# One column of ones in place of sixteen in the sums of keys times values, and a new order of calls

### Which function is being tuned?

```python
def _linear_attention(q, k, v):
    qp = jax.nn.elu(q) + 1.0
    kp = jax.nn.elu(k) + 1.0
    kv = jnp.einsum('bshd,bshm->bhmd', kp, v)
    ksum = jnp.sum(kp, axis=1)
    z = 1.0 / (jnp.einsum('blhd,bhd->blh', qp, ksum) + EPS_ATTN)
    return jnp.einsum('blhd,bhmd,blh->blhm', qp, kv, z)
```

### What does the change do?

Sums now multiplies 129 columns, the values and one column of ones. Masked becomes two VectorE calls: one masks the 128 columns of the values, the other multiplies the 16 mask columns of the heads by the one column of sums, read from PSUM as a scalar per partition. Beside this, the orders of calls of ScalarE, GpSimd, VectorE and TensorE are changed in some 60 places, all of the same kind: neighbouring calls trade places by one to a few positions. No call other than those of masked is added or removed. The two functions, and three examples of the new order (ScalarE, VectorE, TensorE):

```diff
--- before.py
+++ after.py
@@ -545,16 +545,14 @@
                 if i == 0:
                     less_w2_means(0)
                 key_exps(C, i, 0)
+                query_exps(C, i, 0)
                 transposed(B, i, 1)
-                query_exps(C, i, 0)
+                key_exps(D_, i, 0)
                 relu(A, i, 0, 0)
-                key_exps(D_, i, 0)
                 relu(A, i, 0, 1)
+                relu(B, i, 0, 0)
                 query_exps(D_, i, 0)
                 att_transposed(C, i, 0)
-                if i == 0:
-                    less_wo_means(1)
-                relu(B, i, 0, 0)
                 relu(B, i, 0, 1)
                 squares(A, i, 3)
                 if i == 0:
...
@@ -1140,7 +1141,9 @@
             def masked(b, i, l):
 
                 dve.wait_ge(b.s_linps.sem, b.s_linps.value(i, 2 * l + 1))
-                dve.tensor_tensor(b.kv[:, :], b.ps[:, 1, 0:VW], headmask, ALU.mult).then_inc(b.s_kv.sem, 1)
+                dve.tensor_tensor(b.kv[:, 0:D], b.ps[:, 1, 0:D], headmask[:, 0:D], ALU.mult)
+                dve.tensor_scalar(b.kv[:, D:VW], headmask[:, D:VW], b.ps[:, 1, D:D + 1], None, ALU.mult)\
+                    .then_inc(b.s_kv.sem, 1)
 
             def divided(b, i, l):
 
...
@@ -1333,46 +1336,46 @@
             modulation(3)
             modulation(4)
             move(A, 0, 1)
+            scale(C, 0, 1)
             move(B, 0, 1)
-            low(2)
             scale(D_, 0, 1)
-            scale(C, 0, 1)
             for i in range(STEPS):
+                if i == 0:
+                    low(2)
+                    low(3)
                 low_part(D_, i, 0)
-                if i == 0:
-                    low(3)
                 low_part(C, i, 0)
                 low_part(A, i, 1)
                 positive_keys(C, i, 0)
+                positive_queries(C, i, 0)
                 low_part(B, i, 1)
-                positive_queries(C, i, 0)
                 masked(C, i, 0)
                 positive_keys(D_, i, 0)
                 divided(C, i, 0)
-                move(A, i, 2)
                 positive_queries(D_, i, 0)
                 masked(D_, i, 0)
+                move(A, i, 2)
                 move(C, i, 1)
                 divided(D_, i, 0)
+                scale(A, i, 3)
                 if i == 0:
                     low(4)
-                scale(A, i, 3)
                 move(B, i, 2)
                 low_part(A, i, 2)
                 move(D_, i, 1)
                 low_part(C, i, 1)
                 scale(B, i, 3)
+                positive_keys(A, i, 1)
                 if i == 0:
                     low(5)
-                positive_keys(A, i, 1)
                 low_part(B, i, 2)
                 positive_queries(A, i, 1)
                 masked(A, i, 1)
                 if i + 1 < STEPS:
...
@@ -1690,7 +1694,7 @@
 
                 pe.wait_ge(b.s_pos.sem, b.s_pos.value(i, 2 * l + 1))
                 for t in range(TILES):
-                    last = mm(b.ps[:, 1, 0:VW], b.kp[:, t, :], b.v[:, t, :], start=t == 0, stop=t == TILES - 1)
+                    last = mm(b.ps[:, 1, 0:D + 1], b.kp[:, t, :], b.v[:, t, 0:D + 1], start=t == 0, stop=t == TILES - 1)
                 last.then_inc(b.s_linps.sem, 1)
 
             def attend(b, i, l):
...
@@ -1840,15 +1844,14 @@
             out_project(B, 0, 0)
             out_project2(A, 0, 0)
             out_project2(B, 0, 0)
+            fold_weights(3)
             for i in range(STEPS):
-                if i == 0:
-                    fold_weights(3)
                 transposes(D_, i, 0)
+                transposes(A, i, 1)
                 transposes(C, i, 0)
-                transposes(A, i, 1)
+                transposes(B, i, 1)
                 project_keys(D_, i, 0)
                 project_queries(D_, i, 0)
-                transposes(B, i, 1)
                 project_keys(C, i, 0)
                 project_queries(C, i, 0)
                 expand(A, i, 0, 0)
...
```

More of the change, by code:

```diff
@@ L518, in _ @@
             squares(A, 0, 1)
+            high(0)
             centre(B, 0)
-            high(0)
-            bias_rows(1)
+            high(1)
             squares(B, 0, 1)
             transposed(A, 0, 0)
+            bias_rows(1)
             key_exps(A, 0, 0)
@@ L528, in _ @@
             key_exps(B, 0, 0)
-            high(1)
+            squares(D_, 0, 1)
             query_exps(B, 0, 0)
+            centre(C, 0)
+            att_transposed(A, 0, 0)
+            squares(C, 0, 1)
             less_wo_means(0)
-            att_transposed(A, 0, 0)
-            squares(D_, 0, 1)
-            centre(C, 0)
             att_transposed(B, 0, 0)
-            squares(C, 0, 1)
             high(2)
@@ L570, in _ @@
                 key_exps(A, i, 1)
+                query_exps(A, i, 1)
                 transposed(B, i, 2)
-                query_exps(A, i, 1)
+                if i == 0:
+                    less_wo_means(1)
                 relu(C, i, 0, 0)
                 relu(C, i, 0, 1)
+                key_exps(B, i, 1)
+                query_exps(B, i, 1)
                 transposed(D_, i, 1)
-                key_exps(B, i, 1)
                 if i == 0:
                     less_w2_means(1)
-                query_exps(B, i, 1)
-                squares(C, i, 3)
                 att_transposed(A, i, 1)
@@ L583, in _ @@
                 relu(D_, i, 0, 1)
+                squares(C, i, 3)
                 if i == 0:
+                    less_wo_means(2)
                     high(6)
-                    less_wo_means(2)
                 squares(A, i, 4)
@@ L591, in _ @@
                 transposed(A, i, 3)
+                key_exps(C, i, 1)
+                squares(B, i, 4)
+                query_exps(C, i, 1)
+                transposed(D_, i, 2)
                 if i == 0:
                     high(7)
[L594 to L597, removed]
                 relu(A, i, 1, 0)
@@ L606, in _ @@
                 relu(B, i, 1, 1)
+                squares(A, i, 5)
                 squares(C, i, 4)
@@ L637, in _ @@
                 transposed(D_, i, 4)
-                transposed(B, i, 5)
                 relu(A, i, 2, 0)
                 relu(A, i, 2, 1)
+                transposed(B, i, 5)
                 key_exps(D_, i, 2)
-                query_exps(D_, i, 2)
                 if i == 0:
                     less_w2_means(3)
+                query_exps(D_, i, 2)
+                squares(A, i, 7)
+                att_transposed(C, i, 2)
                 relu(B, i, 2, 0)
-                att_transposed(C, i, 2)
-                squares(A, i, 7)
                 relu(B, i, 2, 1)
@@ L662, in _ @@
                 key_exps(B, i, 3)
-                query_exps(B, i, 3)
-                transposed(D_, i, 5)
                 if i + 1 < STEPS:
                     centre(A, i + 1)
+                transposed(D_, i, 5)
                 att_transposed(A, i, 3)
+                query_exps(B, i, 3)
                 squares(C, i, 7)
@@ L682, in _ @@
                 query_exps(C, i, 3)
+                squares(B, i, 8)
                 transposed(D_, i, 6)
@@ L707, in _ @@
                 router_exp(B, i)
+                silu(B, i, 2)
                 silu(A, i, 2)
-                silu(B, i, 2)
+                relu(C, i, 3, 0)
                 relu(C, i, 3, 1)
                 squares(D_, i, 9)
+                silu(A, i, 0)
                 silu(B, i, 0)
-                silu(A, i, 0)
                 coefs(A, i)
@@ L716, in _ @@
                 squares(C, i, 9)
+                silu(A, i, 1)
                 silu(B, i, 1)
-                silu(A, i, 1)
                 if i + 1 < STEPS:
+                    squares(B, i + 1, 1)
                     squares(A, i + 1, 1)
-                    squares(B, i + 1, 1)
                 tokensT(D_, i)
@@ L856, in gated @@
                 pool.tensor_tensor(b.z, x(b, i), mod_row(b, i, 2), ALU.mult).then_inc(b.s_mod.sem, 1)
+            in_rstd(A, 0)
             in_rstd(B, 0)
-            in_rstd(A, 0)
             in_rstd(D_, 0)
-            in_rstd(C, 0)
             rstd(A, 0, 1)
             rstd(B, 0, 1)
+            fold_matrix(2)
+            in_rstd(C, 0)
             add_bias(B, 0, 1)
             add_bias(A, 0, 1)
-            fold_matrix(2)
             fold_matrix(3)
@@ L876, in _ @@
                 add_bias(D_, i, 1)
+                add_bias(A, i, 2)
                 add_bias(C, i, 1)
@@ L879, in _ @@
                     fold_matrix(4)
+                rstd(A, i, 3)
+                if i == 0:
                     fold_matrix(5)
[L881 to L885, removed]
-                if i == 0:
                     fold_matrix(6)
                     fold_matrix(7)
+                rstd(C, i, 2)
                 rstd(B, i, 3)
                 rstd(D_, i, 2)
-                rstd(C, i, 3)
+                add_bias(A, i, 3)
@@ L892, in _ @@
                 add_bias(D_, i, 2)
                 add_bias(B, i, 3)
+                add_bias(C, i, 2)
+                rstd(C, i, 3)
```

(180 more changed lines are left out.)

32 lines of the change are left out of this document (13 added, 19 removed).

### What does the profiler show before the change?

The page is one execution under the profiler, slowest core; times in us unless marked ns, Lnnn a source line. Parts: engine busy times, 40 slices in busy tenths (PEclk is TensorE's granted clock), DMA queues, the critical chain, the costliest instruction groups (busy, mean ns, idle before and its releaser), DMA issues.

```text
span 590.7 us, 13153 instructions
## 1 busy us (share of the span) xinstructions
PE 567.1 (96%) x4578; PEld 536.1 (91%) x4578; DVE 432.6 (73%) x1476; ACT 392.6 (66%) x1392; POOL 259.9 (44%) x431
## 2 busy tenths in 40 slices
PE   6999999999999999998999999999999999999997
PEld 4578899998999999998999999998999999999886
DVE  5857667777886776777986777767897666667785
ACT  3777588886666676687594666687675656656651
POOL 4344387554413356553513346745422344435420
PEclk9999999999999999999999999999999999999999
DMA  6800420220000000000000000000000000000000
GB/s 198 235 6 0 159 70 20 102 79 2 19 2 19 2 2 1 2 2 2 2 19 19 1 1 1 2 1 2 2 19 19 1 3 1 1 2 2 1 19 18
DMA packets 11041, 15.58 MB, mean 26 GB/s; under 512 B 968, under 2 KB 8220, under 8 KB 10592
## 3 DMA queue, kind: packets, MB, share of 16 engines
q1 hardware_dynamic: 8896, 12.52, 6.8%
q0 software_dynamic: 448, 1.25, 0.7%
q10 hardware_dynamic: 1632, 0.98, 0.6%
HBM read 12.61 MB, written 2.14 MB: 25 GB/s over the span
## 4 chain that ended last, share of the span: by engine, by line
PE 86%; ACT 4%; POOL 3%; DVE 3%; issue 3%; DMA 1%; SPq 0%; POOLq 0%; DVEq 0%
PE psB L1585 20%; PE psD L1585 20%; PE psC L1585 20%; PE psA L1585 19%; PE psC L1657 1%; PE psA L1657 1%; PE psB L1657 1%; PE psD L1657 1%; DMA wm<-in_wmod 1%; PE psB L1708 1%; PE psC L1708 1%; PE psD L1708 1%; PE psA L1708 1%; ACT kpB L494 0%; ACT xhiC L435 0%
## 5 line engine op out<-in xcount | busy, mean ns | idle before, releaser
L825 POOL TENSOR_TENSOR rstdC<-msC,neghalf 128x2 f32<-128x2 f32 x20 | 14.0, 699 | 89.3 <-ACT eqkC L458 50.3
L825 POOL TENSOR_TENSOR rstdA<-msA,neghalf 128x2 f32<-128x2 f32 x20 | 14.0, 700 | 44.1 <-ACT eqkA L458 40.2
L1585 PE MATMUL psB<-w,H 128*128 128x128 f32 x256 | 31.4, 276 | 0.0
L1585 PE MATMUL psD<-w,H 128*128 128x128 f32 x256 | 31.4, 276 | 0.0
L1585 PE MATMUL psA<-w,H 128*128 128x128 f32 x256 | 31.2, 275 | 0.0
L1585 PE MATMUL psC<-w,H 128*128 128x128 f32 x256 | 31.1, 275 | 0.0
L1585 PEld LDWEIGHTS psC<-w,H 128*128 128x128 f32 x256 | 30.0, 192 | 0.0
L1585 PEld LDWEIGHTS psA<-w,H 128*128 128x128 f32 x256 | 30.0, 192 | 0.0
L1585 PEld LDWEIGHTS psD<-w,H 128*128 128x128 f32 x256 | 29.8, 191 | 0.0
L1585 PEld LDWEIGHTS psB<-w,H 128*128 128x128 f32 x256 | 29.8, 191 | 0.0
L458 ACT ACTIVATE eqkA<-xA 128x129 f32<-128x129 f32 x64 | 19.3, 305 | 15.1 <-DVE xA L1166 7.9
(11 more groups left out here) (576 smaller groups left out, 2366.4 us busy)
## 6 DMA issues: line engine op xcount, KB each, us to landing
M<-modulation_rows SPq DMA_DIRECT2D x2, 1280.0 KB, 7.9
M<-modulation_rows SPq DMA_DIRECT2D x1, 2560.0 KB, 9.2
out<-X SPq DMA_DIRECT2D x16, 128.0 KB, 1.9
M<-in_attn_W SPq DMA_DIRECT2D x3, 256.0 KB, 3.3
X<-in_attn_x_in ACTq DMA_DIRECT2D x2, 256.0 KB, 3.5
M<-in_attn_W ACTq DMA_DIRECT2D x1, 256.0 KB, 3.7
wo<-in_attn_Wo POOLq DMA_DIRECT2D x1, 256.0 KB, 3.7
wm<-in_wmod SPq DMA_DIRECT2D x1, 256.0 KB, 2.8
```

The source lines that it names most:

```text
L825: pool.tensor_tensor(b.rstd[:, :], b.ms[:, :], neghalf[:, :], ALU.pow).then_inc(b.s_rstd.sem, 1)
L1585: return pe.matmul(o, lhsT, rhs, start=start, stop=stop)
```

### What were the times without the change?

| what | us |
|---|---|
| time, median of 3 runs | 592.32 |
| the profiled execution's own time | 592.54 |
| its span | 590.7 |
| TensorE matmuls busy | 567.1 (96%) |
| TensorE weight loads busy | 536.1 (91%) |
| VectorE busy | 432.6 (73%) |
| ScalarE busy | 392.6 (66%) |
| GpSimd busy | 259.9 (44%) |

### Faster or slower?

The edit hardly moved the run time (-0.37%).

The changed kernel takes 589.61 us, median of six runs (589.37 to 590.98). The kernel before, run beside it, took 592.2 us. The ratio is 0.9963, with a 95% interval of 0.9948 to 0.9978: 2.2 us less by the ratio, 2.6 us by the medians. The forecast was 590.1 us.

A forecast was written before the change was run, and what follows sets the result against it. TensorE was taken to bound the kernel where the change acts. The terms: 592.3 - 2.4 (columns) + 0.5 (second VectorE call) - 0.3 (new order) = 590.1 us, range 586.8 to 594.0.

The forecast's parts named there:

- TensorE bounds the kernel, and a column is worth its streaming time: Between 170 and 450 us TensorE is busy 137 of every 140 us; a column off a matmul saves its streaming time.
- The columns save 256 records of 9.4 ns each, 2.4 us: In sums, 129 columns for 144 save about 9.4 ns in each of 256 records, 2.4 us, all on TensorE.
- The second VectorE call is hidden but for 0.5 us: In masked, attend's matrix comes 0.16 us later, but TensorE's weight loads waited for it just once, 0.3 us; 0.5 us allowed.
- the example that the forecast chose, with 0.8 us: Near 253 us in the kernel before, B's mask is ready 0.8 us before its attend starts.
- a small call of another form: The second masked call was priced by the nearest small VectorE call that reads PSUM, 0.19 us.
- VectorE gets 10 us more work: In masked, net about +0.16 us, 64 times: 10 us more, leaving VectorE still well below TensorE.
- The new order is worth 0.3 us by itself: Reordered calls remove no work, only win or lose TensorE idle time: a few tenths of a microsecond gained, uncertain by 2 us.
- The strongest way to the other side: VectorE's fixed order over four chains delays waiting matmuls, 0.1 us at some 64 layer steps: 594.5 us; chance of slower 0.23.

The follow-up runs named there:

- the second form: Both functions changed in the order of the kernel before, head columns made by a tensor_tensor call reading the PSUM column broadcast, not by tensor_scalar: 591.06 us, ratio 0.9975.

### Why was the prediction right in its sum and wrong in two of its terms?

The time was forecast at 590.1 us and measured at 589.61 us, a change of -0.37% where -0.36% was said. The main cause of the gain is the one that was named: 15 columns fewer in the 256 matmul records of the sums, on an engine that is busy 96% of the time. With the 129 columns put alone into the kernel of before, it took 589.78 us against 592.71 us, 2.9 us less (this kernel leaves out the last 15 columns of sums, which its masking call still reads; the rest of its work is the same). But with the second VectorE call added that gain was gone, 593.31 us, and in the change as it was made the new order brought it back, to 589.61 us. The changed kernel is faster by both together.

Point by point, where "at full clock" means the runs whose mean granted clock of TensorE was 0.999 or 1.000:

- TensorE bounds the kernel, and a column is worth its streaming time: right. The sums' busy time fell from 42.6 to 39.7 us, TensorE's whole busy time by 2.7 us, and the time by 2.8 us at full clock.
- The columns save 256 records of 9.4 ns each, 2.4 us: right in kind, small in size. The traces have 2.9 us of busy time less, 11.3 ns a record. The forecast took the slot of a record from one place, read to 0.01 us; its 2.4 us lies within the interval of the run, 2.1 to 3.9 us less.
- The second VectorE call is hidden but for 0.5 us, as TensorE hardly ever waited for the mask: this step failed. Put alone into the kernel before, the second call made it 0.34% slower (0.21 to 0.47%), 2.8 us at full clock. In the new order, taking it out again gave 1.1 us at full clock, 1.8 us by the ratios. Two things were missed. The trace of before said that TensorE had waited for the mask only once; that tells of waits, and not of how little was to spare: in four of sixteen places of a step the mask was ready only 0.18 to 0.21 us ahead, and the example that the forecast chose, with 0.8 us, was one of the easy ones. A delay of 0.11 to 0.12 us uses that up, and then the first weight load is not hidden, 0.1 us each time. And the new call was priced by a small call of another form. Its source is the mask in SBUF, and 10 of 64 such calls in the order of before took 0.49 to 0.70 us in place of 0.23, until a GpSimd instruction of 256 elements had ended; one place of these, C's third attend, makes 2.0 of the 3.5 us of span that the call costs there. Made as a tensor_tensor from the PSUM column, the call never took over 0.17 us beside the same GpSimd instructions, and the kernel with both functions in the order of before went from 0.11% slower than before to 0.25% faster.
- VectorE gets 10 us more work: it was 13.1 us in the order of before (432.6 to 445.7 us), 8.7 us in the new order.
- The new order is worth 0.3 us by itself, since it can only win idle time of TensorE: the size was near for the order alone, which took 591.66 us, 0.6 us less at full clock (1.5 us by the ratio, 0.9 to 2.1). What failed is that it was added up as a term by itself. With both functions changed, the order took 593.2 us to 589.6 us, 3.6 us. It cuts what the second call costs from 3.7 to 1.1 us at full clock. In the changed kernel 4 of the 64 small calls are long, not 10, and the one that stopped TensorE in every step (0.3 to 0.4 us each time) is not among them.
- The strongest way to the other side, 0.1 us lost at each of 64 layer steps and 594.5 us: by the forecast's own terms 64 times 0.1 is 6.4 us, which makes 592.3 - 2.4 + 6.4 - 0.3 = 596.0 us. Without the new order the kernel did lose in this way, but at five of sixteen places of a step and not at all of them: 593.31 us.

So the sum was -2.4 + 0.5 - 0.3. Taken one after the other, in medians at full clock, the new order brings -0.6 us (592.3 to 591.7), the 129 columns in it -3.2 us (to 588.5) and the second call +1.1 us (to 589.6), -2.7 us in all. In the order of before the columns bring -2.8 us, the second call +3.7 us, and the order after them -3.6 us. The columns and the order gave more than was forecast and the call cost more; the misses cancelled, and that the forecast met the time is no proof of its steps.

What stays open: which of the some 60 moved calls carry the order's own gain. The trace shows shorter waits for C's normalized tokens (2.8 to 0.8 us) and longer ones for D's gated product (1.2 to 2.7 us), and no run takes single moves apart. Open is also whether the new order keeps the granted clock up: 23 of 73 runs in the order of before had a mean of 0.993 or 0.994, none of 19 in the new order, and no trace of such a run was kept. How much of the second form's 2.1 us is the wait for GpSimd and how much the call's shorter duration was not separated by a run either; by place in the traces, 1.57 of 2.9 us of span were at the attend that had waited for a long call.

### What carries over to other kernels?

Before adding a call between a producer and TensorE, list for every place how long the data lay ready, and compare the smallest of these with the delay. A small total in a list of waits doesn't say that there is room, and a lost weight-load overlap doesn't show there even afterwards. Price a small VectorE call by one with the same form and the same kind of source, and look at what GpSimd runs beside it. Judge a new order together with the change that it goes with: here it was worth 0.6 us alone and 3.6 us with the second call.

### What did the hardware show that was not expected?

- A tensor_scalar of VectorE with 16 elements from SBUF was held until a running GpSimd instruction of 256 elements was over, in 10 of 10 such meetings in the order of before and 3 of 4 in the changed kernel; at the fourth the GpSimd instruction had 0.07 us left, and the call took 0.23 us. In the changed kernel, third step, in order of time:

```profile
357.68 0.29 DVE L1144 TENSOR_TENSOR kvA<-psA,K 128x128 f32<-128x128 f32 x1 [0.54 <-PE psA L1589]
...
357.76 0.69 POOL L841 TENSOR_TENSOR xB<-xB,bo_all 128x256 f32<-128x256 f32 x1
...
357.89 0.60 DVE L1145 TENSOR_SCALAR kvA<-K,psA 128x16 f32<-128x16 f32 x1
```

GpSimd's ends at 358.45 and VectorE's at 358.49. The first masking call, which has one source in PSUM and one in SBUF, runs through. The Trainium skill, SBUF — State Buffer, section Who interferes with whom, states that a tensor_scalar of VectorE in a two-port mode and GpSimd share a port pair, that the first to issue keeps it for the whole instruction and the other is fully blocked, and that a VectorE instruction with at most one SBUF input outside those modes does not contend. These traces agree: the tensor_scalar form has calls of 0.49 to 0.70 us, the tensor_tensor form beside the same GpSimd instructions none over 0.17 us. Which mode the call ran in no trace shows. The fourth long call of the changed kernel (74.20 to 74.68 us) ended together with GpSimd's issue of a DMA (73.78 to 74.68 us); beside another such issue, in the order of before, the call took 0.23 us.

- Not every GpSimd instruction holds it: those of two elements (128x2) last 0.7 us as well, and beside them the call kept to 0.22 to 0.23 us, in the changed kernel and with both functions in the order of before. So, against that section, the pair was not kept for the whole of these instructions as the profile draws them. In the changed kernel, near 251.6 us, it starts at 251.57 and ends at 251.79 while GpSimd works on such an instruction from 251.11 to 251.83:

```profile
251.11 0.72 POOL L824 TENSOR_TENSOR rstdC<-msC,neghalf 128x2 f32<-128x2 f32 x1 [1.30 <-ACT eqkC L458]
```

- A column of a float32 matmul record came to 11.3 / 15 = 0.75 ns of busy time here; the slots of 144 and 128 columns in the kernel before, read to 0.01 us, give 10 / 16 = 0.63 ns.
